# Second half of a two-layer gated cross-attention kernel: the last three stages ordered tile by tile, keys from the kept transposed context, rings of buffers

### What does this kernel compute?

```python
x = x + tanh(g_xattn[0]) * L0_xattn(layernorm(x), ctx, mask, bias, ...)   # 32 heads of 128: most of the work
x = x + tanh(g_ffn[0])   * L0_ffn(layernorm(x), qweight, qzeros, scales, bias)
x = x + tanh(g_xattn[1]) * L1_xattn(layernorm(x), ctx, Wq, Wk, ...)
x = x + tanh(g_ffn[1])   * L1_ffn(layernorm(x), base_W, router_W, A, B, expert_map)

def L0_ffn(x):                      # 4-bit weights, unpacked and scaled
    return x @ (scales[g] * (wq - zq[g])) + bias
def L1_xattn(text, features):       # one head of 512
    features_n = rmsnorm(features)
    Q = rmsnorm(text @ Wq.T + bq)
    K = rmsnorm(features_n @ Wk.T + bk)
    return softmax(Q @ K.T / sqrt(512)) @ features_n
def L1_ffn(x):                      # base product, router of 15 outputs, 8 adapters of rank 16
    probs = softmax(x @ router_W.T + router_b)
    w = sum of the 8 largest probs, by the expert they map to
    return x @ base_W.T + base_b + (((x @ A) * w) @ B) * 2
```

### What was edited?

Only the work around and behind the loop changes; products, passes and results stay the same.

- The last group of the loop is unrolled on TensorE, ScalarE, VectorE and GpSimd. In it VectorE unpacks the zeros, makes the router's table and the four pieces of the 4-bit weights, and ScalarE scales the key weights by `fn_w` and splits the key and 4-bit weights. Their loads are issued earlier.
- The gate and the residual are folded into the first attention's accumulator: `acc` starts as `x + gate*layernorm(x)`, and each output is added with the gate as a scalar. The second load of `x` and the eight additions of `x` behind the loop go.
- The last four output units of the last group use banks 4 to 7.
- The keys of the second attention are made from `ct`, the transposed and split context of the first layer. `fn_w` is in the weights, and the context's norm `krr` is applied when the product is emptied. The eight context transposes and their splits go. The normalised context itself (`cs`) only gets `fn_w`; its norm is applied to the turned probabilities.
- The three stages are ordered tile by tile in three waves: 4-bit network with keys, queries with scores and attention, adapters with base product. Each step of a wave takes one unit of each kind, for different tiles.
- Statistics, roots and offsets are made per tile. The variance, root and offset move to GpSimd (three small instructions a tile), as do the mean square and root of keys and queries (two a tile).
- Buffers become rings: two slots for normalised tiles per stage, two for queries, probabilities and their turned form, four for keys in the making; banks are shared by kind of work.

```diff
@@ buffers @@
-    tmp = place("tmp", [P, B, D], fp32)
-    qt1 = place("qt1", [P, B, KC, P], fp32)
-    pr1 = place("pr1", [P, B, P], fp32)
+    wt_b = place("wt_b", [P, 2, KC, D], fp32r)
+    xnr = place("xnr", [P, 4, D], fp32)
+    qbr = place("qbr", [P, 2, D], fp32)
+    qtr = place("qtr", [P, 2, KC, P], fp32)
+    kraw = place("kraw", [P, HB, D], fp32)
+        slot = lambda u, n: (u % 2, 2 + u % 2, u % HB)[n]
+        ra_bank = (2, 3, 6, 7, 6, 7, 6, 7)
+        base_bank = (2, 3, 0, 1)
@@ gpsimd @@
-                half_root(0, "ve0", rs1, ve1, "rs0")
-                w_split_lo(W_FFN)
-                half_root(1, "ve0", rs1, ve1, "rs0")
-                half_root(0, "k2_ms", k2rr, k2ms, "k2_rr")
-                add_row(0, R_FFN, "xn0", "rsf")
...
+                def norm(u, n):
+
+                    one = slice(u, u + 1)
+                    pool.wait_ge(S[f"ag{n}"], u + 1)
+                    pool.tensor_scalar(ve1[:, one], mv1[:, u, 1:2], EPS_LN, None, ALU.add).then_inc(S[f"ve{n}"], 1)
+                    pool.wait_ge(S[f"ve{n}"], u + 1)
+                    pool.tensor_tensor(rs1[:, one], ve1[:, one], mhalf[:, 0:1], ALU.pow).then_inc(S[f"rs{n}"], 1)
+                    pool.wait_ge(S[f"rs{n}"], u + 1)
+                    pool.tensor_scalar(nmr[:, one], mv1[:, u, 0:1], rs1[:, one], -1.0, ALU.mult, ALU.mult).then_inc(S[f"nr{n}"], 1)
...
+                for u in range(B):
+                    if u < 5:
+                        key_root(u + 2)
+                    if u:
+                        norm(u - 1, 1)
+                    if u == 6:
+                        key_root(7)
+                    if u < 4:
+                        norm(u + 4, 0)
+                    if u < 6:
+                        add_row(u + 2, R_FFN, "xn0", "rsf")
+                    if u == 1:
+                        split_lo("qry", 2)
+                        split_lo("qry", 3)
+                    if u > 1:
+                        features(u - 2)
...
@@ vector @@
+                dve.tensor_scalar(rscale[:, :], rstd[:, :], tg[:, 0:1], None, ALU.mult).then_inc(s_var, 1)
...
-                    dve.tensor_tensor(acc[:, b, :], acc[:, b, :], bank[i % RING][:, :], ALU.add).then_inc(s_dev, 1)
+                    dve.scalar_tensor_tensor(out=acc[:, b, :], in0=bank[i % RING if to is None else to][:, :], scalar=tg[:, 0:1],
+                                             in1=acc[:, b, :], op0=ALU.mult, op1=ALU.add).then_inc(s_dev, 1)
...
+                        if last and h == 0:
+                            zeros()
+                            router_tables()
+                        if last and h in (1, 2):
+                            dequant(2 * h - 2)
...
+                def key(u):
+
+                    dve.wait_ge(S["k_mm"], u + 1)
+                    dve.wait_ge(s_bk, 16)
+                    if u >= HB:
+                        dve.wait_ge(S["k_T"], u - HB + 1)
+                    dve.scalar_tensor_tensor(out=kraw[:, u % HB, :], in0=bank[2 + u % 2][:, :], scalar=krr[:, u:u + 1],
+                                             in1=bkr[:, :], op0=ALU.mult, op1=ALU.add).then_inc(S["k_b"], 1)
@@ tensor @@
-                transpose(HALVES[0], ["k_fn"], cs, "k_T")
-                pe.wait_ge(s_wl, W_KEY + KC)
-                for u in HALVES[0]:
-                    product(u, "k_lo", wt_a, D, "k_mm", u)
-                transpose(HALVES[1], ["k_fn"], cs, "k_T")
...
+                keys(0)
+                keys(1)
+                T(0, 0)
+                T(1, 0)
+                keys(2)
+                for u in range(B):
+                    ffn(u)
+                    if u < 6:
+                        T(u + 2, 0)
+                    else:
+                        T(u - 6, 1)
+                    if u:
+                        keys_turned(u - 1)
+                    if u < 4:
+                        keys(u + 3)
+                    elif u == 5:
+                        keys(7)
+                for u in range(B):
+                    queries(u)
+                    if u < 6:
+                        T(u + 2, 1)
+                    if u == 7:
+                        T(0, 2)
+                    if u == 0:
+                        keys_turned(7)
+                    if u:
+                        queries_turned(u - 1)
+                    if u >= 2:
+                        scored(u - 2)
+                    if u >= 3:
+                        probs_turned(u - 3)
+                    if u >= 4:
+                        attended(u - 4)
+                T(1, 2)
+                adapters(0)
+                queries_turned(7)
+                scored(6)
+                probs_turned(5)
+                attended(4)
...
+                T(7, 2)
+                adapters(5)
+                adapters(6)
+                weighted_turned(0)
+                adapters(7)
                 for u in HALVES[0]:
                     experts(u)
...
+                base(4)
+                base(5)
+                base(6)
+                weighted_turned(1)
+                base(7)
                 for u in HALVES[1]:
                     experts(u)
```

More of the change, by code:

```diff
@@ L115, in build @@
     xnorm = craw
+    l0_end = after_l0
+    HB = B // 2
+    zq = nc.alloc_sbuf_tensor_at("zq", [P, D // 8], i32, offset=l0_end)
+    cursor[0] = l0_end + 256
+    qw = place("qw", [P, D], i32)
+    zint = place("zint", [P, D], i32)
+    scl = place("scl", [P, D], fp32)
+    after_dequant = cursor[0]
+    cursor[0] = l0_end + 256
+    rows = place("rows", [P, 3, D], fp32)
+    R_FFN, R_BQ, R_BASE = range(3)
+    assert cursor[0] == after_dequant
+    onehot = place("onehot", [P, NEXP, ROUT], fp32)
@@ new lines, in build @@
+    emap = place("emap", [P, ROUT], fp32)
+    emap_i = place("emap_i", [P, ROUT], i32)
+    rb = place("rb", [P, ROUT], fp32)
+    experts8 = place("experts8", [P, NEXP], fp32)
+    fncol = place("fncol", [P, KC], fp32)
+    qkcol = place("qkcol", [P, KC], fp32)
+    st1 = place("st1", [P, B, 6], fp32)
+    mv1 = place("mv1", [P, B, 2], fp32)
+    small = place("small", [P, 13, B], fp32)
+    k2ss, k2ms, k2rr, ve1, rs1, nmr, qss, qms, qsc, nm1, es1, rc1, rg1 = (small[:, i, :] for i in range(13))
@@ L238, in build @@
[L238 to L241, removed]
+        WEIGHTS = ("key", "ffn", "qry", "base", "ra")
+        s_raw = {n: sem(f"t_raw_{n}") for n in WEIGHTS}
+        s_thi = {n: sem(f"t_hi_{n}") for n in WEIGHTS}
+        s_tlo = {n: sem(f"t_lo_{n}") for n in WEIGHTS}
+        s_scaled = sem("t_key_scaled")
+        s_dq = sem("t_dequant_in")
+        s_small = sem("t_small_in")
@@ new lines, in build @@
+        s_bk = sem("t_bk_in")
+        s_fnw = sem("t_fnw_in")
+        s_rows = sem("t_rows_in")
+        s_cs = sem("t_ctx_in")
+        s_bm1 = sem("t_bm_in")
+        s_prep = sem("t_tables")
+        s_quant = sem("t_dequant_steps")
+        HALVES = [range(0, HB), range(HB, B)]
+        part = lambda q: slice(q * HB, q * HB + HB)
+        slot = lambda u, n: (u % 2, 2 + u % 2, u % HB)[n]
+        ra_bank = (2, 3, 6, 7, 6, 7, 6, 7)
+        base_bank = (2, 3, 0, 1)
+        LAST = GROUPS - 1
@@ L306, in _ @@
[L306 to L313, removed]
@@ L374, in _, with group @@
                 rest(0)
-                with pool.Fori(1, GROUPS) as g:
+                def group(g):
                     w_lo(g, "k0")
@@ L419, in _, with split_lo @@
-                w_split_lo(W_RA)
-                half_root(1, "q_ms", qrr, qms, "q_rr")
-                for u in range(B):
-                    pool.wait_ge(S["ve2"], u + 1)
-                    pool.tensor_tensor(rs1[:, u:u + 1], ve1[:, u:u + 1], mhalf[:, 0:1], ALU.pow).then_inc(S["rs2"], 1)
-                for q in range(2):
-                    add_row(q, R_BASE, "xn2", "rsb")
+                with pool.Fori(1, LAST) as g:
+                    group(g)
+                group(LAST)
+                def split_lo(n, c):
+                    raw, hi, lo = wchunk(n, c)
+                    pool.wait_ge(s_thi[n], c + 1)
+                    pool.tensor_tensor(lo, raw, hi.bitcast(fp32), ALU.subtract).then_inc(s_tlo[n], 1)
@@ new lines, in add_row, with features @@
+                def add_row(u, row, xn, done):
+                    pool.wait_ge(S["rows"], 2)
+                    pool.wait_ge(S[xn], u + 1)
+                    pool.tensor_tensor(acc[:, u, :], acc[:, u, :], rows[:, row, :], ALU.add).then_inc(S[done], 1)
+                def features(u):
+                    pool.wait_ge(s_cs, 16)
+                    pool.wait_ge(s_fnw, 16)
+                    pool.tensor_tensor(cs[:, u, :], cs[:, u, :], fnw[:, :], ALU.mult).then_inc(S["cs"], 1)
+                for c in range(KC):
+                    split_lo("key", c)
@@ new lines, in _ @@
+                for c in range(KC):
+                    split_lo("ffn", c)
+                norm(0, 0)
+                norm(1, 0)
+                split_lo("qry", 0)
+                split_lo("qry", 1)
+                key_root(0)
+                norm(2, 0)
```

(248 more changed lines are left out.)

887 lines of the change are left out of this document (404 added, 483 removed).

### What did one profiled run look like?

How to read it: one execution, slowest core, us unless ns; L and a number is a source line. 1 busy time by engine, 2 the same in 40 slices (tenths; PEclk the granted TensorE clock), 3 DMA queues, 4 the chain that set the end, 5 groups by cost and what they waited for, 6 DMA issues and landing times.

```text
span 1048.1 us, 14907 instructions
## 1 busy us (share of the span) xinstructions
PE 1011.4 (97%) x5200; PEld 854.5 (82%) x5200; DVE 495.4 (47%) x996; ACT 422.0 (40%) x1160; POOL 312.8 (30%) x229
## 2 busy tenths in 40 slices
PE   7999999999999999999999999999999988879888
PEld 6888888888888888888888888888888877658685
DVE  5665513551355135513551255125512579774684
ACT  6554234423442344234423442344234443545530
POOL 4351305130513051305130513051305151343140
PEclk9999999999999999999999999999999998879999
DMA  8021101110101010101110101011100242100002
GB/s 299 21 81 31 61 21 61 31 61 20 60 30 60 20 60 30 60 20 60 30 60 20 60 30 60 20 60 30 60 20 0 66 171 91 41 20 1 1 1 80
DMA packets 16586, 52.62 MB, mean 50 GB/s; under 512 B 2480, under 2 KB 2864, under 8 KB 15664
## 3 DMA queue, kind: packets, MB, share of 16 engines
q1 hardware_dynamic: 15552, 50.96, 14.2%
q10 hardware_dynamic: 1008, 1.32, 0.4%
HBM read 50.18 MB, written 2.10 MB: 50 GB/s over the span
## 4 chain that ended last, share of the span: by engine, by line
PE 87%; DVE 6%; issue 3%; ACT 2%; POOL 1%; DMA 0%; ACTq 0%; SPq 0%; DVEq 0%; POOLq 0%
PE bank L1157 32%; PE bank L1169 16%; PE bank L1213 16%; PE bank L1276 6%; PE bank L1199 5%; PE bank L1179 5%; PE bank L1190 3%; ACT kt L597 1%; PE bank L1353 1%; DVE st L856 1%; PE bank L1315 1%; DVE zint L913 1%; PE bank L1268 1%; DVE tt L877 1%; PE bank L1112 1%
## 5 line engine op out<-in xcount | busy, mean ns | idle before, releaser
L1157 PE MATMUL bank<-xt,wq 128*128 128x512 f32 x768 | 185.6, 392 | 0.0
L1157 PE MATMUL bank<-ct,wk 128*128 128x512 f32 x768 | 181.6, 392 | 0.4 <-DVE ct L735 0.4
L1213 PE MATMUL bank<-wvo,ao 128*128 128x512 f32 x768 | 180.3, 392 | 0.0
L1169 PE MATMUL bank<-wvo,ct 128*128 128x512 f32 x768 | 178.1, 390 | 0.2 <-POOL wvo L337 0.2
L1169 PEld LDWEIGHTS bank<-wvo,ct 128*128 128x128 f32 x768 | 143.4, 188 | 30.0 <-POOL wvo L337 0.6
L1157 PEld LDWEIGHTS bank<-ct,wk 128*128 128x128 f32 x768 | 142.7, 188 | 29.8 <-DVE ct L735 1.1
L1213 PEld LDWEIGHTS bank<-wvo,ao 128*128 128x128 f32 x768 | 142.4, 188 | 28.3
L1157 PEld LDWEIGHTS bank<-xt,wq 128*128 128x128 f32 x768 | 142.4, 188 | 28.3
L337 POOL TENSOR_TENSOR wk<-stage,wk 128x512 fp32r<-128x512 f32 x32 | 42.4, 1324 | 296.0 <-ACT wk L465 296.0
L337 POOL TENSOR_TENSOR wvo<-stage,wvo 128x512 fp32r<-128x512 f32 x64 | 82.2, 1318 | 161.9 <-ACT wvo L465 161.9
L481 ACT ACTIVATE prob<-prob,nmax 128x128 f32<-128x128 f32 x256 | 99.2, 390 | 59.8 <-DVE nmax L792 59.8
(11 more groups left out here) (142 smaller groups left out, 1139.3 us busy)
## 6 DMA issues: line engine op xcount, KB each, us to landing
stage<-in_w SPq DMA_DIRECT2D x63, 512.0 KB, 3.3
xraw<-in_x SPq DMA_DIRECT2D x2, 1024.0 KB, 11.5
bias<-in_bias SPq DMA_DIRECT2D x8, 256.0 KB, 2.7
cs<-in_ctx SPq DMA_DIRECT2D x4, 512.0 KB, 8.3
tmp<-in_x SPq DMA_DIRECT2D x2, 1024.0 KB, 7.6
out<-acc SPq DMA_DIRECT2D x8, 256.0 KB, 2.0
craw<-in_ctx ACTq DMA_DIRECT2D x4, 256.0 KB, 5.5
craw<-in_ctx SPq DMA_DIRECT2D x4, 256.0 KB, 5.9
```

Of the source, the lines that this page charges most:

```text
L1157: mm = pe.matmul(bank[un_of[first][u] % RING][:, :], w[:, i, c, :], t[:, j, c, half(s)], start=(c == 0 and i + j == 0), stop=(c == KC - 1 ...
L1169: mm = pe.matmul(bank[un_of[first][u] % RING][:, :], ct[:, i, c, b * P:(b + 1) * P], wvo[:, j, c, :], start=(c == 0 and i + j == 0), stop= ...
L1213: mm = pe.matmul(bank[un[u] % RING][:, :], ao[:, h, i, b * P:(b + 1) * P], wvo[:, j, h, :], start=(h == heads[0] and i + j == 0), stop=(h ...
```

### How fast was the old version?

| | before |
|---|---|
| time, median of 3 runs | 1050.8 us |
| time of the profiled execution | 1050.2 us |
| span of its profile | 1048.1 us |
| TensorE matmul busy | 1011.4 us, 97% |
| VectorE busy | 495.4 us, 47% |
| ScalarE busy | 422.0 us, 40% |
| GpSimd busy | 312.8 us, 30% |
| 800 to 840 us of the span (inside the loop) | TensorE busy 40.0 of 40 us |
| 870 to 1048.1 us (behind the loop) | TensorE busy 156.2 of 178.1 us, granted clock 0.92 |

### What was predicted before the run?

The prediction took the stretch behind the loop, TensorE's work plus idle time, as what counts: 859.4 + 2 stalls + 140 work + 27 idle = 1028 us span; with 2.5 us above it, 1031 us, range 1015 to 1045.

### Faster or slower?

The edit saved 4.0% of the run time.

The kernel after takes 1008.7 us (median of 4 runs, 1008.54 to 1011.29); the kernel before, beside it, 1051.3. The ratio is 0.9601, with a 95% interval of 0.9582 to 0.9620: 42.6 us less, 4%. The profiled execution took 1008.72 us, with a span of 1006.9.

A forecast was written before the change was run, and what follows sets the result against it.

The forecast's parts named there:

- other work for TensorE while a tile is prepared: Last three stages: tile order gives TensorE other work while one tile is normalised, though not perfectly; 27 us idle remain.
- TensorE's work, predicted 140 us: Behind the loop: TensorE's products, transposes and scores at full clock take 140 us in the new kernel, 143.5 in the old.
- 2 us of stalls: Last loop group: weight preparation moves in where VectorE has room, with 2 us allowed for stalls.
- The idle time, predicted 27 us: New stretch behind the loop: 27 us idle, from two waves, the router, and the last addition and store.
- 10 us of idle TensorE in the first wave: First wave behind the loop: 10 us idle, as the chain from statistics to low part must fit between GpSimd's work.
- 4 in the second: Second wave behind the loop: 4 us of idle time.
- 9 around the router: Around the router, behind the loop: 9 us of idle time.
- 4 at the end: End of the kernel: 4 us for the last addition and store.
- GpSimd's load, about 49 us beside 52 of TensorE: First wave: GpSimd's norms, key roots, row operations and weight splits take about 49 us beside TensorE's 52.
- The old idle time, read as 45 us: Old stretch behind the loop: about 45 us not TensorE's work, but weight preparation, low-part waits, router and last store.
- The way to the other side, 1058 us: Each of 24 tile steps waits some 2 us for GpSimd's chain; 48 us idle, 4 stalls; slower overall had chance 0.05.
- The keys from the kept context, counted at 3.5 us: Behind the loop: the old kernel turns eight tiles more, 143.5 us of TensorE's work against 140.

### Why was the prediction wrong?

The prediction was 1031 us, with a range of 1015 to 1045; the time is 1008.7. It had the direction right, and also the way in which waits go away, other work for TensorE while a tile is prepared. Wrong was the idle time that it left in the new order, and how it read the old one.

**The main cause.** In the new order TensorE has work for other tiles between turning a tile and the product that needs it, so the split by ScalarE and VectorE is hidden. It hardly stands idle, and its clock does not fall: waits of 25.0 us behind the loop became 0.7 us, and the granted clock went from 0.92 to 1.00. With that look-ahead alone taken away in the first of the three waves, the kernel took 1028.8 us instead of 1008.7, and in the first two waves 1051.0. That this is the time before is a coincidence. Before, the waits lay at the head of the stretch behind the loop (6.0 us, behind the unpacking of the zeros) and mostly where the list went on to the next four tiles or the next kind of product; in between, other tiles' work covered the splits.

The order is not the whole gain. The kernel before with its 4-bit weights and tables made in the last group of the loop, and the residual folded in, took 1034.1 us, 17.8 less. Moving this preparation back behind the loop in the kernel after cost 22.1 us. From 1034.1 to 1008.7 it is 25.4 us; 3.5 to 8.8 of them are the keys from the kept context, measured by putting their work back, and 17 to 22 are left, as an estimate, for the order and the statistics per tile together. No run parts these two. The losses in the single runs do not add up to the gain, as each undone part opens its own gaps.

**TensorE's work, predicted 140 us: held.** From the last output product to the last product of all it took 140.3 us, 0.7 of them a wait, so 139.6. Pricing each kind of work by pieces of the chain that ran at full clock was sound.

**The last group, predicted "2 us of stalls" for the added preparation: 2.7 us, and 1.4 ahead of it, whose cause stays open.** The stretch began at 863.3 us instead of 859.2. The size was nearly right, the reason was wrong: with this work taken out of the last group TensorE still waited 2.3 us there for the probabilities. GpSimd splits the key weights from 841 us on, and VectorE's scaling of the probabilities beside it took 1.76 us. In the kernel before with the same work added to its last group, but the key weights split only from 852 us on, it took 0.69 us and there was no such wait.

**The idle time, predicted 27 us: about 4. This is the step that failed.** The prediction allowed 10 us of idle TensorE in the first wave, 4 in the second, 9 around the router and 4 at the end. It measured 0, 0, 0.7 and 3.3, 23 us less, and the forecast was 22.3 us too high. (The later start of the stretch, 1.9 us, and a smaller difference of time and span, 0.7, are the largest of the rest.)

For the first wave the prediction added up GpSimd's load, about 49 us beside 52 of TensorE. That was near: a norm is 0.22 + 0.57 + 0.27 us and handovers, and GpSimd was busy 39 us of the wave's 51, and 65 to 93% of each 10 us from 880 to 910. I turned a sum of loads close to full into idle time. What counts is whether the answer comes within the distance between two entries of TensorE's list. Between turning a tile and its product lay 6.8 to 9.5 us of work for other tiles in that wave, and the high and low part need 1.5 to 1.9 us, as the runs without look-ahead there show. In the last wave, around the router, base products of other tiles stood in the list in the same way.

**The old idle time, read as 45 us: 25.** The prediction took all that TensorE's work at full clock did not fill for waiting and for preparation. The waits were 25.0 us and the last addition and store 3.2; about 17 us were TensorE's own work at a lower granted clock, which fell at the gaps. This reading is no term of the forecast, which was built up from work at full clock. With the preparation moved back behind the loop one gap of 18.4 us came, and the product behind it took 5.49 us instead of 2.75.

The Trainium skill, in "TensorE: Matmul & The Clock Gate", section "What's actually happening", tells of two states, 1.2 GHz for an idle array and 2.4 GHz for a busy one. The trace agrees: the granted clock reads 0.50, the lower of the two, in the middle of the gap of 18.4 us, and the first product behind it took twice its time.

**The way to the other side, 1058 us: not in this order.** It had each of 24 tile steps wait some 2 us for the chain through GpSimd. No step did. Without look-ahead in two waves 14 waits of 1.5 to 3.0 us came and the time was 1051.0, but these were for the splits by ScalarE and VectorE.

**The keys from the kept context, counted at 3.5 us:** putting that work back cost 8.8 us, 3.5 for TensorE and the rest mostly one wait of 2.4 us at the end of the first wave and the clock behind it. The high part that TensorE waited for stood there in ScalarE's list behind another entry, which waited 3.8 us for GpSimd.

### What carries over to other kernels?

Count how much independent work an in-order engine has between handing a tile over and needing it back. In the first wave it was over three times what the other engines' answer took, and the idle time was close to nil, with GpSimd 65 to 93% busy; without it a wait came with every tile and a lower clock with some of them. When the gaps went, the time lost to the lower clock went too, so read the granted clock of a stretch before pricing its waits. Work that nothing in the new order hides, such as unpacking weights, is best put ahead of it: behind the loop it cost 22 us, while in the last loop group TensorE had no wait for it.

### What did the runs show of the hardware?

VectorE and GpSimd hold each other up in some pairs, by more than their busy shares suggest. With the preparation put back behind the loop, the same subtraction of two SBUF tiles (L993) ran once alone and three times beside a split by GpSimd. From the timeline of VectorE, then of GpSimd:

```profile
877.73 0.69 DVE L993 TENSOR_TENSOR stage<-stage,zint 128x512 f32<-128x512 int32 x1
...
879.97 1.79 DVE L993 TENSOR_TENSOR stage<-stage,zint 128x512 f32<-128x512 int32 x1
...
883.30 1.82 DVE L993 TENSOR_TENSOR stage<-stage,zint 128x512 f32<-128x512 int32 x1
```

```profile
879.95 1.26 POOL L417 TENSOR_TENSOR wt_f<-stage,wt_f 128x512 fp32r<-128x512 f32 x1 [4.44 <-ACT wt_f L615]
883.28 1.29 POOL L417 TENSOR_TENSOR wt_f<-stage,wt_f 128x512 fp32r<-128x512 f32 x1 [2.07 <-ACT wt_f L615]
```

GpSimd started 0.02 us ahead each time (the third pair, at 886.65, is like the others), and the subtraction took its 0.69 us and most of GpSimd's 1.26 on top. The Trainium skill has this in "SBUF — State Buffer", section "Who interferes with whom": a VectorE instruction with two SBUF inputs shares a port with a GpSimd instruction that reads SBUF, and whichever comes first holds it to its end; the rows agree.

The eight small instructions that unpack the zeros took 6.8 us in the kernel before, beside GpSimd's multiplications by `fn_w`, and 0.94 us in the last group after, where GpSimd did nothing. Behind them stood the low part for which TensorE waited 6.0 us at the head of the old stretch. The first two lines are from the timelines of VectorE and GpSimd before, the third is from after.

```profile
859.92 6.82 DVE L913 TENSOR_SCALAR zint<-zq 128x64 int32<-128x64 int32 x8
```

```profile
856.01 9.93 POOL L406 TENSOR_TENSOR cs<-cs,fnw 128x512 f32<-128x512 f32 x8
```

```profile
782.36 0.94 DVE L973 TENSOR_SCALAR zint<-zq 128x64 int32<-128x64 int32 x8
```

A pairing like that of the subtraction lies under TensorE's wait of 2.3 us for `prob` in the last group: the scaling of `prob` takes 0.69 us a piece where GpSimd is idle, and up to 1.76 beside the split of the key weights in the kernel after.

```profile
842.46 1.76 DVE L920 TENSOR_TENSOR prob<-prob,rinv 128x512 f32<-128x512 f32 x1
```

```profile
841.10 5.50 POOL L417 TENSOR_TENSOR wt_a<-stage,wt_a 128x512 fp32r<-128x512 f32 x4 [19.02 <-ACT wt_a L615]
```

The clock's part of a gap's price is not fixed. The same wait of 2.27 us for `prob`, in front of the same work, left the granted clock at 1.00 from 845 to 850 us in the kernel after, and the 18 matmuls behind it took 4.35 us. With the preparation moved back the clock was 0.66 there and they took 5.58.

```profile
845.00:850.00 5.00, 2.80 (x15) 2.39 (x16) 4.01 (x6) 0.00 (x0) 5.00 (x5) 1.00 0.44 144
```

```profile
845.00:850.00 5.00, 3.79 (x12) 3.19 (x13) 3.06 (x4) 0.00 (x0) 0.61 (x1) 0.66 0.66 211
```
